# A Mamba-style decoder layer on 8 cores: the dt weights move to ScalarE's queue, and GpSimd's segment operands are made later

## The diff under test

SyncE no longer issues unit 0, which stood second among the weights. ScalarE issues it, after a wait for the first half of x, and ahead of group 0's convolution parameters. GpSimd waits for both halves of `h_all` (`h_copied` 2) before it makes the segment operands.

```diff
         def _(sp):
             for h in range(2):
                 sp.dma_start(half(early, h), half(x_d, h)).then_inc([x_in, x_second][h], 16)
-            for u in (1, 0, *range(2, N_MIX)):
+            for u in range(1, N_MIX):
                 if u == PAR_AT:
                     for dst, src in ((par[:, CPG:], par_d[:, CPG:]), (gnw[:], gn_d)):
                         sp.dma_start(dst, src).then_inc(par_in, 16)
                 if u >= RAW:
 
                     free_raw(sp, u - RAW)
-                n = KD * P if u == 0 else UNIT
-                sp.dma_start(raw_slot(u)[:, 0:n], w_d[u, :, 0:n]).then_inc(w_in[u % RAW], 16)
+                sp.dma_start(raw_slot(u), w_d[u]).then_inc(w_in[u % RAW], 16)
...
             first_r = seg_r[:, 0, :].rearrange("c (h i) -> c h i", h=HB)
+            pool.wait_ge(h_copied, 2)
             nc.gpsimd.memset(first_r, 1.0).then_inc(seg_made, 1)
             nc.gpsimd.memset(seg_l[:], 1.0).then_inc(seg_made, 1)
...
             act.dma_start(rows_line, rows_d[0:1].rearrange("o n h -> o (n h)")).then_inc(rows_in, 16)
+            act.wait_ge(x_in, 16)
+            act.dma_start(raw_slot(0)[:, 0:KD * P], w_d[0, :, 0:KD * P]).then_inc(w_in[0], 16)
             act.dma_start(par[:, 0:CPG], par_d[:, 0:CPG]).then_inc(par_first_in, 16)
             h_high(0)
             h_high(1)
```

## The program it belongs to

```python
x = x + mixer(layernorm(x))
x = x + cross_attention(layernorm(x), ctx)      # ctx 375 x 1024, softmax(q k^T) k
x = x + ffn(layernorm(x))                       # routed scales, sign(weight)

def mixer(x):
    h = x * rsqrt(mean(x * x) + EPS) * norm_w
    proj = h @ in_proj_w.T                      # gate 8192 | hid 8192, B 1024, C 1024 | dt 128
    gate, hBC, dt = split(proj)
    hid, B, C = split(silu(causal_conv4(hBC)))
    dt = softplus(dt + dt_bias)                 # 128 heads
    cs = cumsum(-exp(A_log) * dt)
    y = (C @ B.T * exp(segment sums of cs)) @ (hid * dt) + Dp * hid
    y = group_rmsnorm(y * silu(gate)) * gnorm_w # 8 groups of 1024
    return x + y @ out_proj_w.T
```

## Where the time went without the edit

| | us |
|---|---|
| median of 3 runs | 400.33 |
| lowest, highest | 399.58, 400.67 |
| the profiled execution's own time | 400.75 |
| its span (slowest core; others from 396.2) | 399.0 |
| TensorE busy | 385.2 (97%) |
| VectorE busy | 353.9 (89%) |
| ScalarE busy | 335.3 (84%) |
| GpSimd busy | 64.0 (16%) |

### Its profile

The page is one execution under the profiler, slowest core; times in us unless marked ns, Lnnn a source line. Parts: engine busy times, 40 slices in busy tenths (PEclk is TensorE's granted clock), DMA queues, the critical chain, the costliest instruction groups (busy, mean ns, idle before and its releaser), DMA issues.

```text
span 399.0 us, 6625 instructions; the slowest of 8 cores (396.2 to 399.0 us)
## 1 busy us (share of the span) xinstructions
PE 385.2 (97%) x2379; PEld 297.0 (74%) x2379; DVE 353.9 (89%) x546; ACT 335.3 (84%) x444; POOL 64.0 (16%) x80
## 2 busy tenths in 40 slices
PE   5989999999999989999999999999999999999996
PEld 4846787668777867778777877787777877777675
DVE  4469899889999989999999999999999999997475
ACT  1269999989999789989799879997999899877741
POOL 4321111110210122012111111011201400116400
PEclk9999999999999999999999999999999999999999
DMA  7999999999999999999999899998999899699401
GB/s 176 291 342 336 318 342 341 332 337 342 335 339 332 341 337 332 328 338 318 296 340 345 302 308 326 337 359 260 309 347 345 291 297 333 248 219 333 164 2 46
DMA packets 17956, 119.34 MB, mean 299 GB/s; under 512 B 2662, under 2 KB 3183, under 8 KB 3847
## 3 DMA queue, kind: packets, MB, share of 16 engines
q1 hardware_dynamic: 16994, 118.05, 89.6%
q0 software_dynamic: 768, 0.84, 0.9%
q10 hardware_dynamic: 162, 0.03, 0.1%
HBM read 118.28 MB, written 0.63 MB: 298 GB/s over the span
## 4 chain that ended last, share of the span: by engine, by line
PE 67%; DMA 14%; DVE 10%; issue 4%; ACT 3%; SPq 0%; DVEq 0%; ACTq 0%
PE proj L447 27%; DMA raw<-in_w 14%; PE acc L532 14%; PE t_pre L555 6%; PE y_ps L635 4%; DVE w_lo L1327 3%; PE proj L459 3%; DVE conv L1414 2%; PE proj L464 2%; PE seg_ps L621 1%; PE acc L909 1%; PE proj L474 1%; PE t_pre L428 1%; DVE w_lo L1329 1%; PE t_mix L610 1%
## 5 line engine op out<-in xcount | busy, mean ns | idle before, releaser
L1329 DVE TENSOR_TENSOR w_lo<-raw,w_hi 128x2048 fp32r<-128x2048 f32 x48 | 108.5, 2290 | 2.2 <-ACT w_hi L958 2.2
L958 ACT CAST w_hi<-raw 128x2048 fp32r<-128x2048 f32 x48 | 91.4, 1911 | 6.5 <-DMA raw<-in_w 6.2
L447 PE MATMUL proj<-w_hi,h_hi 128*112 128x512 f32 x192 | 79.6, 415 | 0.0
L1319 DVE SCALAR_TENSOR_TENSOR w_lo<-raw,gnw,w_hi 128x1024 fp32r<-128x1024 f32 x64 | 79.0, 1291 | 0.2 <-ACT w_hi L949 0.2
L447 PE MATMUL proj<-w_lo,h_hi 128*112 128x512 f32 x192 | 75.7, 394 | 0.0
L447 PE MATMUL proj<-w_hi,h_lo 128*112 128x512 f32 x192 | 75.4, 393 | 0.0
L949 ACT ACTIVATE w_hi<-raw,gnw 128x1024 fp32r<-128x1024 f32 x64 | 70.1, 1149 | 1.5 <-DMA raw<-in_w 1.5
L1414 DVE SCALAR_TENSOR_TENSOR conv<-t_pre,par,conv 128x111 f32<-128x111 f32 (+2 forms) x240 | 59.5, 323 | 6.0 <-ACT conv L996 6.0
L401 POOL TENSOR_TENSOR skip<-hid,rows 112x512 f32<-112x512 f32 x16 | 22.4, 1402 | 188.4 <-ACT hid L1010 188.4
L532 PE MATMUL acc<-w_hi,y_hi 128*112 128x512 f32 x112 | 45.7, 408 | 0.9 <-DVE y_lo L1447 0.9
L532 PE MATMUL acc<-w_lo,y_hi 128*112 128x512 f32 x112 | 44.1, 394 | 0.0
(11 more groups left out here) (250 smaller groups left out, 606.5 us busy)
## 6 DMA issues: line engine op xcount, KB each, us to landing
raw<-in_w SPq DMA_DIRECT2D x108, 1024.0 KB, 17.7
raw<-in_ctx_t SPq DMA_DIRECT2D x1, 1504.0 KB, 16.9
raw<-in_ctx_n SPq DMA_DIRECT2D x1, 1500.0 KB
raw<-in_w SPq DMA_DIRECT2D x1, 512.0 KB, 12.0
decay<-in_x SPq DMA_DIRECT2D x2, 224.0 KB, 3.5
hid<-in_ffn_bias POOLq DMA_DIRECT2D x1, 448.0 KB, 10.3
out_x<-base SPq DMA_DIRECT2D x1, 224.0 KB, 2.4
out_x<-base SPq DMA_DIRECT2D x2, 112.0 KB, 1.8
```

The costliest lines, as they stand in the source:

```text
L447: mm = pe.matmul(dst, l[:, k, :], w(u)[:, cols(j)], start=first and j == 0 and n == 0, stop=last and j == len(k_tiles) - 1 and n == 2)
L958: nc.scalar.copy(hi_of(u)[:], raw_slot(u)).then_inc(hi_done, 1)
L1319: a = stt(lo_of(u)[:, c], raw_slot(u)[:, c], gnw[:, t:t + 1], hi_of(u)[:, c].bitcast(F32), ALU.mult, ALU.subtract)
L1329: tt(lo_of(u)[:], raw_slot(u), hi_of(u)[:].bitcast(F32), ALU.subtract).then_inc(lo_done, 1)
```

## On the chip

Run time went up by 0.62%.

The kernel became slower. Its median is 403.07 us over 13 executions (before 400.33), and the ratio to before is 1.0062, 95% interval 1.005 to 1.0075. That is outside the predicted range, which ended at 401.7.

The account below looks back on a forecast made before the run. The start was taken as bound by unit 1's landing, about 0.5 us later, most of it made up while transfers set the pace; 400.33 + 0.2 carried gave about 400.5 us, between 399.3 and 401.7.

Parts of the forecast that it names:

- Unit 1 lands about 0.5 us later: Kernel start: a quarter of unit 0 going ahead costs 0.7 us, so unit 1 lands about 0.5 us later, near 11.4.
- The 0.1 to 0.2 us that x was to gain without the parameters beside it: Kernel start: x may come some 0.1 to 0.2 us sooner without the parameters' transfer beside it.
- The rate of 185 GB/s: Last 2.35 us before unit 1 landed: transfer engines 0.99 busy at 185 GB/s, so taken as having no free room.
- Unit 0 well ahead of 16: Before the dt products, which began at 16.02 us: unit 0 on ScalarE's queue would land well ahead of 16 us.
- a strongest case against built on unit 1 alone (401.7 us): Kernel start: half of unit 0 gets ahead of unit 1, costing 1.4 us, and TensorE carries all of it: 401.7 us.
- Most of a late start is made up while the stream sets the pace: From 80 to 200 us: ScalarE's 6.2 us of weight waits absorb most of 0.5 us; 0.2 us is carried.
- The segment operands, made later, do no harm, and the weighing gains little: Early kernel: operands made some 2.5 us later, first copied far behind; the weighing, at 0.62 us, gains little from quiet GpSimd.

## Afterwards

### Why the prediction was wrong

**The main cause.** The change made the kernel 0.62% slower because the weights of dt, moved to ScalarE's queue, landed later (17.29 us instead of about 14.2 on the slowest core), and pushed group 0's convolution parameters behind them. With the weights of dt alone returned to SyncE's queue, and all the rest of the change kept, the kernel took 399.28 us beside 399.74 before (ratio 1.0000, interval 0.9988 to 1.0012). The loss has two parts:

- The parameters. Their 25 KB landed 16.8 us after their issue instead of 8.1. They held ScalarE's first tap, VectorE's taps and, only by the order of the work on these two engines, the dt chain: the bias of dt came at 23.37 us instead of 19.37. This delays every core, and it opens the gap of about 3 us on TensorE ahead of the cumulation, behind which the clock fell to 0.50 on four of the eight profiled cores, the slowest among them. With the parameters alone put back ahead of the wait, the median core went from 399.5 to 397.6 us (397.2 before), that gap to 0.44 us, and no core fell there.
- The clock. TensorE idled for the weights of dt, 0.4 to 2.8 us on the cores of the changed kernel, and on the three with 2.46 us or more its granted clock fell to 0.50 behind that idle time. There the late parameters hid the cost; with the parameters put back it shows, and the slowest core sets the time: executions with a core whose mean clock was below 0.99 had a median of 401.92 us and those without 400.18. With 8 products of the identity, whose results nobody uses, in that gap as well, no profiled core fell behind it, none of 72 had a mean below 0.99, and the kernel took 400.08 us (ratio 1.0013, interval 0.9997 to 1.0029), though dt's products started no earlier.

How much of the 0.62% belongs to each stays open, since the intervals of the kernel with the parameters put back (1.0026 to 1.0064) and of the changed kernel overlap, and the late parameters bring a fall of the clock of their own; the spans of the cores tell the kernels apart better than the ratios.

**"Unit 1 lands about 0.5 us later": wrong, and the other way round.** It was reckoned that bytes of the dt weights would go ahead of unit 1's. On the slowest core unit 1 landed 8.3 us after its issue instead of 9.1, and its products began at 10.08 us instead of 10.89; in the median of the cores they began 0.36 us sooner. What brought unit 1 in sooner wasn't tested. What made the turned input ready sooner is measured: the scalings of the input on VectorE took 1.00 us instead of 1.68 on every core, with GpSimd's fills of the segment operands out of their way. The 0.1 to 0.2 us that x was to gain without the parameters beside it don't show: its first half was there at 3.98 us before and 4.01 after, in the median of the cores (4.36 and 3.76 on the slowest). The rate of 185 GB/s, which the sum took for the most that could be moved, was no ceiling either: the same core moved 332 to 356 GB/s between 16 and 24 us before, at about the same busy share.

**"Unit 0 well ahead of 16": wrong; this is the step that failed first.** The prediction had the weights of dt (unit 0) landed well before TensorE was ready for them. They landed 13.5 us after their issue at 3.76, at 17.29 us, and TensorE waited 2.37 us for them; on SyncE's queue they took 10.9 to 12.0 us and were issued 1.6 us sooner. No landing time was worked out for them, only how many of their bytes could get ahead of unit 1's. Between 4 and 17 us SyncE's queue had 70.8% of the transfer engines' time and moved 2.58 MB, and ScalarE's had 21.8% and moved 0.53 MB. The Trainium skill, "DMA: Bandwidth & Descriptors", section "Queues, rings and completion order", says that each transfer engine takes whole packets from its queues in turn; a queue of its own is then a place in the round and no priority, and the trace agrees as far as it shows the smaller transfer finishing late while units 2 and 3 behind unit 1 were being served.

**The parameters were left out of the sum.** The prediction used group 0's parameters only as something whose absence would speed x. It named no landing time for them, so their wait stood at nothing without a reason, though the diff puts them behind 0.52 MB in one queue and the first tap needs them. They landed 16.8 us after their issue, and ScalarE waited 11.18 us for them. This is where the 4 us of the dt chain come from, and a strongest case against built on unit 1 alone (401.7 us) could not hold it. The fall of the clock, too, was no term of the sum.

**"Most of a late start is made up while the stream sets the pace": right in kind, with a limit that wasn't named.** In the two kernels with the parameters early, the first product of unit 4, the first of the split weight units, came 2.1 and 2.2 us late (29.1 and 29.2 instead of 27.0) and cores with a mean clock of 0.99 or more ended 0.4 and 0.7 us late. With the dt chain placed ahead of the taps it came 2.8 us late and such cores ended 0.9 us late, and in the changed kernel 5.3 us late and 2.3 us. So a part of the lateness is carried at each of these sizes, a fifth to a third of 2.1 us and four tenths of 5.3: 1.4 to 3.0 us were made up. By then TensorE was 120.00 of 120 us busy between 80 and 200 us, where it had been 117.93 on the slowest core.

**The segment operands, made later, do no harm, and the weighing gains little: right.** The weighing is the product with the norm's weights; its step took 0.62 us before and after. With GpSimd's wait alone the kernel took 400.29 us beside 399.89 (ratio 1.0011, interval 0.9994 to 1.0027). The operands were done at 14.40 us instead of 13.56, so 0.8 us later and not the 2.5 that were predicted. The gain was in the scalings before the weighing, 0.7 us, and did not reach the end.

### What to carry to other kernels

When a transfer changes its queue, write down a landing time for everything issued behind it, however small, and look for work that waits for that only by the order of an engine. Ask of each gap on TensorE whether it can bring the clock down, on any one core: the slowest of eight sets the time, so 9 cores of 80 with a lower mean clock made seven of ten executions 1.7 us longer here. Look at every core's clock by stretch, as a mean over the run hides a fall of a few microseconds. Slack in a stream that sets the pace forgives a part of a late start; here 5.3 us of it cost 2.3 at the end.

### What the runs showed of the hardware

- 0.5 MB on ScalarE's queue, with nothing large ahead of it there, took 12.3 to 13.8 us to land beside SyncE's full queue (40 cores of five kernels); behind 1 MB on SyncE's own queue it took 10.5 to 12.3 (24 cores of three).
- 25 KB of parameters took 6.4 to 8.3 us when ScalarE issued them near 1.7 us, 10.1 to 10.9 when issued near 4 us behind nothing large, and 15.4 to 16.8 behind those 0.5 MB.
- In the wait for the weights of dt, idle times of 2.02 us (one core) and of 2.46 to 3.40 us (six cores of three kernels) preceded a fall of the granted clock to 0.50, while 2.37 us on one core and up to 2.02 us on others did not. In the changed kernel 10 of 80 cores had a mean clock below 0.99, in the kernel before none of 136; yet seven of the changed kernel's eight profiled cores had a stretch at 0.50 after 16 us, with means of 0.991 to 0.995.
- Two scalings of 112x512 floats on VectorE took 1.68 us where GpSimd's fills of the segment operands (127x448) came in beside the second (0.55 and 1.21 us), and 1.00 us (twice 0.55) in every kernel where the fills came later. The Trainium skill, "SBUF — State Buffer", section "SBUF: two separate sides", says that VectorE, in some of its modes, and GpSimd share one pair of ports, and that one of them holds it for a whole instruction. The trace agrees for the fills; beside a small operation of GpSimd on 112x1 numbers (0.78 us) the scaling was not held.
